# Source scores as one float32 number, and slot scores by float32 matmuls behind the turned one-hot rows

**Trace summary.** One profiled execution on the slowest core, in us unless ns is written; L12 is line 12 of the kernel. 1 busy time (PEld: TensorE's weight loads), 2 busy tenths in 40 slices (PEclk: granted clock), 3 DMA queues, 4 the chain that ended last, 5 costly groups with the idle time before them and its releaser, 6 DMA issues.

```text
span 2456.8 us, 39697 instructions
## 1 busy us (share of the span) xinstructions
PE 1671.7 (68%) x11942; PEld 1367.3 (56%) x11942; DVE 1644.4 (67%) x6960; ACT 945.9 (39%) x1265; POOL 1366.6 (56%) x1401
## 2 busy tenths in 40 slices
PE   4657877777775637888863666663788884666665
PEld 3324544445444536777753665563777773566655
DVE  2558898888888446777852445543777774667776
ACT  4567777777770023333321111111233231222332
POOL 2023425334254277777607777746777772777773
PEclk9767788878876556655655555555555555555555
DMA  9999999999991112222201222211222220222121
GB/s 332 303 371 419 409 402 404 407 395 396 407 405 20 20 27 31 35 33 34 32 11 28 36 35 35 35 25 26 33 34 34 35 34 16 30 35 33 31 34 23
DMA packets 133495, 336.81 MB, mean 137 GB/s; under 512 B 76589, under 2 KB 78637, under 8 KB 100462
## 3 DMA queue, kind: packets, MB, share of 16 engines
q1 hardware_dynamic: 89774, 286.41, 31.1%
q0 software_dynamic: 43520, 48.13, 13.0%
HBM read 321.03 MB, written 13.40 MB: 136 GB/s over the span
## 4 chain that ended last, share of the span: by engine, by line
DMA 30%; POOL 19%; issue 18%; PE 15%; DVE 12%; ACT 4%; SPq 1%; DVEq 1%; POOLq 0%; ACTq 0%
DMA adjq<-adj 23%; POOL arena L491 19%; PE ps L693 7%; DMA arena<-table,arena 6%; PE ps L544 4%; DVE arena L1401 2%; PE ps L559 2%; ACT arena L912 1%; PE ps L675 1%; PE ps L757 1%; SPq L395 1%; ACT arena L900 1%; DVE arena L1374 1%; DMA table<-tab 1%; ACT arena L923 1%
## 5 line engine op out<-in xcount | busy, mean ns | idle before, releaser
L491 POOL DMA_INDIRECT arena<-table,arena x1360 | 1349.2, 992 | 1055.5 <-issue 415.5
L693 PE MATMUL ps<-arena 128*128 128x66 f32 x3680 | 738.2, 396 | 223.1 <-DVE arena L1451 90.4
L693 PEld LDWEIGHTS ps<-arena 128*128 128x128 f32 x3680 | 726.1, 308 | 235.0 <-issue 195.7
L900 ACT ACTIVATE arena<-adjq 128x2048 bf16<-128x2048 int32 x256 | 489.0, 1910 | 211.8 <-DMA adjq<-adj 210.7
L923 ACT ACTIVATE arena<-arena 128x1408 f32<-128x1408 bf16 (+1 forms) x128 | 182.4, 1426 | 613.6 <-DVE arena L1374 313.0
L1374 DVE TENSOR_SCALAR arena<-arena 128x128 bf16<-128x128 bf16 x1472 | 361.8, 274 | 2.9 <-issue 2.9
L642 PE MATMUL ps<-arena 128*128 128x512 bf16 (+2 forms) x1792 | 332.7, 359 | 0.0
L642 PEld LDWEIGHTS ps<-arena 128*128 128x128 bf16 x1792 | 149.3, 119 | 188.1 <-issue 138.4
L675 PE MATMUL ps<-arena 128*128 128x48 bf16 x1472 | 69.7, 214 | 266.9 <-DVE arena L1401 266.8
L912 ACT ACTIVATE arena<-ps 128x512 bf16<-128x512 f32 (+1 forms) x288 | 150.9, 575 | 247.6 <-PE ps L757 247.5
L675 PEld LDWEIGHTS ps<-arena 128*128 128x128 bf16 x1472 | 61.8, 117 | 277.6 <-DVE arena L1401 212.0
(11 more groups left out here) (158 smaller groups left out, 1869.6 us busy)
## 6 DMA issues: line engine op xcount, KB each, us to landing
adjq<-adj SPq DMA_DIRECT2D x256, 1024.0 KB, 8.8
arena<-table,arena POOLq DMA_INDIRECT x1360
table<-tab SPq DMA_DIRECT2D x80, 138.0 KB, 3.5
arena<-x_turned SPq DMA_DIRECT2D x1, 2048.0 KB, 15.2
result<-nodes SPq DMA_DIRECT2D x16, 128.0 KB, 2.0
w<-weights SPq DMA_DIRECT2D x1, 346.8 KB
nodes<-x SPq DMA_DIRECT2D x1, 0.2 KB, 22.6
```

Of the source, the lines that this page charges most:

```text
L491: pool.indirect_dma_start(feat[:, b, e, :], None, tables[l % 2], bass.IndirectOffsetOnAxis(ap=idx[:, at:at + 1], axis=0)).then_inc(gathere ...
L693: mm = pe.matmul(ps[:, 6, k * TC:(k + 1) * TC], rows[:, j, :], edges(e), start=(e == SPAN[k][0]), stop=(e == SPAN[k][1] - 1))
L900: act.activation(ab[:, b, r * QC:(r + 1) * QC], adjq[:, r, :], ACT.Copy, accum_out=rs[:, bass.ds(t, 1), r]).then_inc(converted, 1)
```

**Timings so far.**

- time, median of 3 runs: 2455.73 us (2452.36 to 2458.0)
- the profiled execution: 2458.53 us, span 2456.8 us
- PE busy: 1671.7 us (68%)
- DVE busy: 1644.4 us (67%)
- ACT busy: 945.9 us (39%)
- POOL busy: 1366.6 us (56%)

**Task.**

```python
def _gat_layer(h, adj_mask, W_l, lw, lb, a):      # aggregations 0 and 1
    Wh = h @ W_l
    L1, L2 = (lw[:C], lw[C:])
    u = Wh @ L1 @ a                               # own score of a row
    v = Wh @ L2 @ a                               # source score of a column
    c = lb @ a
    e = jax.nn.leaky_relu(u + v.T + c, negative_slope=ALPHA)
    scores = jnp.where(adj_mask, e, NEG_INF)
    att = jax.nn.softmax(scores, axis=1)
    return jax.nn.elu(att @ Wh)
...
# aggregation 2: a @ x / deg;  3 and 4: the same attention with other weights
x = _layernorm(x + _L0_gnn_ref(...), axis=-1)
x = _layernorm(x + _L1_gnn_ref(...), axis=-1)
x = _layernorm(x + _L2_gnn_ref(...), axis=-1)
x = _layernorm(x + _L3_gnn_ref(...), axis=-1)
```

**Change tried.** The table row loses its three extra words. The weighted one-hot slots `qv` become float32 from the one source score, with 16 columns per tile pair instead of 48 bf16 ones. `slot_values` multiplies them with the float32 copy of the one-hot rows instead of the bf16 original. In aggregations 1, 3 and 4 it is moved behind `turned_rows` and the turning of the nodes, and waits for both halves of `stf`. `row_max` no longer adds three parts up, and the splitting of the score in `take_products` goes.

```diff
-TW = TC + 3
+TW = TC
...
-        rows0b = rows0.bitcast(BF16).rearrange("p (e i h) -> p e i h", i=P, h=2)[:, :, :, 1]
...
-        qv = take(NE * SLOTS * 3, BF16).rearrange("p (e s r) -> p e s r", s=SLOTS, r=3)
+        qv = take(NE * SLOTS).rearrange("p (e s) -> p e s", s=SLOTS)
...
                 for j, (k, e) in enumerate(PAIRS):
-                    mm = pe.matmul(ps[:, bank, k * SLOTS * 3:(k + 1) * SLOTS * 3], rows[:, j, :],
-                                   qv[:, e, :, :].rearrange("p s r -> p (s r)"),
+                    mm = pe.matmul(ps[:, bank, k * SLOTS:(k + 1) * SLOTS], rows[:, j, :], qv[:, e, :],
                                    start=(e == SPAN[k][0]), stop=(e == SPAN[k][1] - 1))
...
-                        slot_values(rows0b, OWN_BANK)
+                        slot_values(rows0f, OWN_BANK)
...
                 def turn_of(g, i, b):
-                    if gat and has(g):
-                        gn = g + (gats_before(l) * NGR + 1)
-                        pe.wait_ge(q_ready, gn)
-                        slot_values(st[:, b, :, :], 4)
-
                     if l == 1 and has(g - 3):
                         turn(3, g - 3, 1 - b, Sparse)
                     if gat and has(g):
                         turned_rows(g, b)
                     if l < NL - 1 and has(g - 2):
                         turn(AFTER[l][0], g - 2, b, Sparse)
+                    if gat and has(g):
+                        gn = g + (gats_before(l) * NGR + 1)
+                        pe.wait_ge(q_ready, gn)
+                        pe.wait_ge(stf_ready, g * 2 + ((l - 1) * NGR + 1) * 2)
+                        slot_values(stf, 4)
...
-                score_count.start((l + path.products // NGR) * NGR * 3, g, 3)
-                clink = lambda ins: link(ins, score_count, between)
-                dve.tensor_copy(halves[2][:, :, :, 0:C + 1], both[:, :, :, 0:C + 1])
+                dve.tensor_copy(halves[2][:, :, :, 0:C + 1], both[:, :, :, 0:C + 1]).then_inc(table_ready, 1)
...
-                v, hi, mid, lo = (tab[:, bass.ds(g * UT, UT), c] for c in (C, C + 2, C + 3, C + 4))
-                top = lambda o, a: dve.tensor_scalar(o.bitcast(I32), a.bitcast(I32), 16, 16, ALU.logical_shift_right,
-                                                     ALU.logical_shift_left)
-                clink(top(hi, v))
-                clink(dve.tensor_tensor(lo, v, hi, ALU.subtract))
-                clink(top(mid, lo))
-                dve.tensor_tensor(lo, lo, mid, ALU.subtract).then_inc(table_ready, 1)
+                dve.wait_ge(table_ready, g + (l + path.products // NGR) * NGR + 1)
...
-                all4 = [P, NE, SLOTS, 3]
-                dve.tensor_tensor(qv, q.unsqueeze(3).to_broadcast(all4),
-                                  f_of(b)[:, :, C + 2:C + 5].unsqueeze(2).to_broadcast(all4),
+                dve.tensor_tensor(qv, q, f_of(b)[:, :, C].unsqueeze(2).to_broadcast([P, NE, SLOTS]),
                                   ALU.mult).then_inc(q_ready, 1)
...
-                slink(dve.tensor_reduce(vs, ps[:, 4 if l else OWN_BANK, 0:UT * SLOTS * 3].rearrange("p (j r) -> p j r", r=3), AX, ALU.add))
                 vs3 = vs.rearrange("p (k s) -> p k s", k=UT)
-                slink(dve.tensor_tensor(vs3, vs3, vbias[:, n, :], ALU.add))
+                found = ps[:, 4 if l else OWN_BANK, 0:UT * SLOTS].rearrange("p (k s) -> p k s", k=UT)
+                slink(dve.tensor_tensor(vs3, found, vbias[:, n, :], ALU.add))
```

More of the change, by code:

```diff
@@ L263, in build @@
         fs_ready = sem("fs_ready")
-        score_step = sem("score_step")
         table_ready = sem("table_ready")
@@ L1005, in _ @@
             epi_count = Count(epi_step)
-            score_count = Count(score_step)
             post_count = Count(vec_step)
@@ L1045, in _, with take_products @@
             dve.wait_ge(const_made, 6)
-            def take_products(n, g, path=Sparse, stored=False, between=None):
+            def take_products(n, g, path=Sparse, stored=False):
                 l = LAYER_OF[n]
@@ L1521, in build_and_first_layer @@
                             if has(scored):
-                                sparse_count.start(0, scored, 20)
+                                sparse_count.start(0, scored, 19)
                                 row_max(0, scored)
@@ L1546, in turn_of @@
                     if gat and has(g):
-                        sparse_count.start(gats_before(l) * NGR * 20, g, 20)
+                        sparse_count.start(gats_before(l) * NGR * 19, g, 19)
                         edge_scores(l, g, i, b)
@@ L1558, in turn_of @@
                     if l < NL - 1 and has(g - VEC_LAG[l]):
-                        take_products(AFTER[l][-1], g - VEC_LAG[l], Sparse, True, between)
+                        take_products(AFTER[l][-1], g - VEC_LAG[l], Sparse, True)
                     if has(g - 2):
```

**Estimate beforehand.** The prediction took GpSimd's row gathers to bound the sparse layers, with TensorE's chain nearly filling each turn. Longer turns added 16 x 34 = 544 us and the build nothing, giving 3000 us, range 2890 to 3080.

**Outcome.** The kernel now needs 21.4% more time.

The changed kernel takes 2982.95 us (2974.47 to 2986.79, 4 runs) against 2456.86 us (2452.36 to 2460.68, 4 runs) for the kernel before in the same comparison: ratio 1.2137, 95% interval 1.2108 to 1.2167. The profiled execution has a span of 2984.8 us, 528.0 us more than before.

The account below looks back on a forecast made before the run.

Parts of the forecast that it names:

- What bounds the kernel: Sparse layers 1, 3, 4: GpSimd's gathers start a turn every 22.13 us; TensorE's chain nearly fills it, some 2 us spare.
- The price of a pass: slot_values in the layers: 46 float32 passes at half clock take 10 us, the cost in weights, not columns.
- Its rival: Float32 passes with 16 columns take some 0.05 us, hide in gather waits: 2450 us; faster 0.02, within 0.2% 0.02.
- The chain of a turn: Layer 3: sums 10.05, copy 7.6, slot values 10, maxima 2.1, to next sums 3.9: 33.7 us, 11.5 more.
- Aggregation 1: Layer 1 turns one tile set more, so each of its turns grows by about 13.5 us.
- The build: Held by the adjacency loads, with its float32 passes near the full clock; no added time counted.
- The sparse aggregations: Layers 1, 3 and 4: turns longer by about 13.5, 11.5 and 9 us, 16 x 34 = 544 us.

**Why the prediction was right in the whole and wrong in two terms.**

The change costs 526 us because each group's slot matmuls, 23 bf16 ones that took 1.10 us, became 46 float32 passes that take 10.00 us at half clock, in a loop on TensorE that had only 2 to 3 us to spare in a turn. With only their place changed, and the matmuls left in bf16, the kernel took 2554.5 us; with the float32 matmuls at the head of the turn, where the bf16 ones had stood, and ScalarE's second half copy brought forward for them, it took 2888.8 us. Beside 2453.2 us before and 2983.0 us with the whole change, that gives the place about 100 us and the float32 passes, with the wait for the float32 rows that they need, most of the rest.

- **What bounds the kernel.** The prediction said that GpSimd's gathers set a turn of 22.13 us in aggregations 1, 3 and 4 and that TensorE's chain nearly fills it. That holds for 3 and 4, where the distance from one sums group to the next was 22.3 and 22.2 us on the mean and GpSimd issued without a pause. In aggregation 1 the turn was already 23.0 us: only its first six edge-score steps on VectorE waited for gathers, and three of GpSimd's issues themselves waited 2 to 3 us. After the change GpSimd's share of the chain that ended last fell from 19% to 4%, and turns follow TensorE's chain: over 15 turns the mean distance of the sums is 34.0 us in aggregation 1, 33.0 in aggregation 3 and 31.4 in aggregation 4. Aggregation 2, which has no slot matmuls, kept its time (377.55 and 377.07 us), so narrower gathers gave nothing there.
- **The price of a pass.** The prediction took it from passes with 4 and with 66 columns that cost nearly the same, and said 10 us for 46. Measured: 10.00 us with 16 columns, at the granted clock 0.50. Its rival, passes of some 0.05 us that hide in the waits for gathers, is not what happened: a pass took 10.00/46 = 0.217 us. The Trainium skill ("TensorE: Matmul & The Clock Gate", section "Weight-path perf modes — Fast Weight Load (FWL) and DoubleRow") states that the fast weight load is used for 128 weights whose type is not FP32. This trace agrees: 23 bf16 loads were busy for 0.97 us, 46 float32 loads for 9.89 us, 0.042 and 0.215 us each at the same clock.
- **The chain of a turn.** For aggregation 3 the prediction added up sums 10.05, up to the end of ScalarE's copy 7.6, slot matmuls 10, row maxima 2.1, from the own scores to the next sums 3.9: 33.7 us. One turn measured 10.05 + 7.43 + 10.00 + 2.36 + 3.68 = 33.52 us; the mean of 15 is 33.0.
- **Aggregation 1 was over-sized.** The prediction added 13.5 us in each of 16 turns to a turn of 22.13 us, 216 us in all; it lost 172.2. The turn grew by 34.0 - 23.0 = 11.0 us, which over 15 distances is 165 us. The base was too low, since the turn before was 23.0 us, and the turn after was too high: 34.0 us and not 35.6, at a mean clock of 0.55, where a group's passes took 146.0/16 = 9.1 us and not 10. Aggregation 3 lost 166.1 us where 16 x 11.5 = 184 were counted; aggregation 4 lost 143.4 where 144 were counted.
- **The build was counted as nothing, and lost 46.9 us.** This step failed. The prediction held that the adjacency loads bound the build and that its float32 passes run near the full clock. The first is true only while TensorE keeps up: after the change ScalarE's conversions waited 63.4 us for TensorE's folds (before, 210.7 of their 211.8 us of waiting was for the loads), and the last one ended at 769.8 us in place of 740.8, 29 us later. The second took the sums, 5.33 us at clock 1.00, for all float32 groups: the 13 slot groups of that stretch took 8.8 us each. Behind the last conversion three more slot groups, of 9.12, 9.97 and 9.96 us in place of about 1 us each, hold back the first gather of aggregation 1; from that conversion to this gather it was 139.1 us instead of 121.2, which is the other 18 us. With float32 slots in the build alone the kernel took 72 us more than before, so the passes are enough to cause such a loss; why it is more than 46.9 us stays open.
- **Errors that cancel.** The sparse aggregations were put 62 us too high and the build 47 us too low. That the sum of 3000 us stood within 17 us of 2983 is luck to that extent.

**What to carry to other kernels.**

Before replacing several bf16 matmuls with one float32 matmul, price the passes by their number, type and weights, and not by their columns: here 46 float32 passes with 128x128 weights took 10.00 us with 16 columns and 10.05 us with 66, and 23 bf16 matmuls with 48 columns took 1.10 us, so the cut from 48 columns to 16 bought nothing. Then add the new time to the loop that runs on that engine from one turn to the next, not to its busy share: TensorE was busy for 68% of the span and had only 2 to 3 us free in a turn. And a stage that is held by its loads may have a second limit just under the first, as this build had; ask by how much each engine is ahead, at the clock that the new matmuls themselves will be granted.

**What the runs showed that was not expected.**

- Float32 slots cost the build more by themselves than as part of the whole change. With the old table and the splitting of the scores the first gather of aggregation 1 came 63.1 us later than before; with the whole change it came 46.9 us later. That VectorE's dropped work or the narrower rows give this back is not shown.
- The granted clock within one turn of the build goes both ways. It was 1.00 from 495.00 to 501.35 us, where TensorE was busy for 5.22 us and last waited 1.13 us for VectorE. In the slot group that follows it was 0.93 up to 503 us and 0.50 from there to 510 us, although TensorE never paused. From 517 to 521 us, and in the sums at 535.15 us, it was 1.00 again. None of the 13 slot groups of the build kept the full clock to its end (7.2 to 9.97 us), while the sums groups, 46 passes too but with 66 columns, took 5.33 us. A pass costs 5.33/46 = 0.116 us at 1.00 and 10.05/46 = 0.218 us at 0.50, so its price in a sum needs the clock of its own stretch.
